# Tokenizer preparation ahead of the embedding sums, earlier key spreads, and exponential table loads placed by hand

**Trace summary.** How to read it: one execution, slowest core, us unless ns; L and a number is a source line. 1 busy time by engine, 2 the same in 40 slices (tenths; PEclk the granted TensorE clock), 3 DMA queues, 4 the chain that set the end, 5 groups by cost and what they waited for, 6 DMA issues and landing times.

```text
span 601.7 us, 13478 instructions
## 1 busy us (share of the span) xinstructions
PE 531.8 (88%) x4812; PEld 429.4 (71%) x4812; DVE 417.9 (69%) x1139; ACT 282.2 (47%) x548; POOL 321.1 (53%) x350
## 2 busy tenths in 40 slices
PE   0569999998999999999977899986998899999997
PEld 0247767686767767686643476665998699999996
DVE  3766867677677866677784368887885867676774
ACT  2215454344534453343621355763466465556563
POOL 6738144751559235760551345963565556666664
PEclk9979999999999999999997989997898999999998
DMA  8200001000100001000010001310042256465660
GB/s 258 87 2 15 3 6 49 13 0 0 29 24 13 0 4 48 0 0 0 0 52 1 1 1 54 91 31 1 0 85 66 79 124 138 111 137 119 134 132 20
DMA packets 23720, 29.01 MB, mean 48 GB/s; under 512 B 3777, under 2 KB 21729, under 8 KB 23554
## 3 DMA queue, kind: packets, MB, share of 16 engines
q1 hardware_dynamic: 21762, 26.37, 18.0%
q10 hardware_dynamic: 1600, 1.52, 0.8%
q0 software_dynamic: 320, 0.63, 0.3%
HBM read 27.21 MB, written 1.30 MB: 47 GB/s over the span
## 4 chain that ended last, share of the span: by engine, by line
PE 67%; DVE 12%; POOL 8%; issue 8%; ACT 4%; DMA 0%; POOLq 0%; DVEq 0%; ACTq 0%; SPq 0%
PE ps L488 7%; PE ps L1307 6%; PE ps L1417 5%; PE ps L1416 5%; PE ps L1418 5%; PE ps L532 4%; PE ps L515 4%; PE ps L1274 4%; PE ps L1460 3%; PE ps L1457 3%; PE ps L1458 2%; PE ps L506 2%; POOL k_exp L672 2%; PE ps L736 2%; POOL x_tok L844 2%
## 5 line engine op out<-in xcount | busy, mean ns | idle before, releaser
L945 POOL TENSOR_TENSOR hg_lo<-qT,hg_hi 128x384 fp32r<-128x384 f32 (+1 forms) x102 | 102.1, 1001 | 71.4 <-ACT hg_hi L1152 64.5
L672 POOL TENSOR_TENSOR k_exp<-kT,const 128x512 f32<-128x512 f32 x80 | 82.7, 1060 | 62.2 <-PE ps L494 22.3
L1144 ACT ACTIVATE qT<-ps 128x384 f32<-128x384 f32 (+1 forms) x102 | 49.3, 484 | 69.0 <-PE ps L1418 69.0
L1416 PE MATMUL ps<-h_hi,w_lo 128*128 128x384 f32 (+1 forms) x204 | 70.3, 345 | 0.3 <-POOL h_lo L933 0.2
L1417 PE MATMUL ps<-h_hi,w_hi 128*128 128x384 f32 (+1 forms) x204 | 68.9, 338 | 0.0
L1418 PE MATMUL ps<-h_lo,w_hi 128*128 128x384 f32 (+1 forms) x204 | 68.7, 337 | 0.0
L715 POOL TENSOR_TENSOR veps<-mv,eps_t 128x3 f32<-128x3 f32 (+2 forms) x36 | 7.3, 204 | 106.6 <-DVE mv L701 106.4
L604 ACT ACTIVATE probsT<-ps 128x512 f32<-128x512 f32 (+2 forms) x58 | 37.4, 645 | 55.6 <-PE ps L515 46.9
L642 DVE TENSOR_REDUCE neg_max<-ps 128x8 f32<-128x512 f32 (+2 forms) x58 | 40.8, 704 | 30.0 <-PE ps L494 22.2
L1874 DVE TENSOR_TENSOR qT<-qT,ps 128x384 f32<-128x384 f32 (+1 forms) x102 | 55.6, 545 | 6.0 <-ACT qT L1144 1.4
L488 PE MATMUL ps<-k_exp,qT 128*64 128x256 f32 x384 | 53.3, 399 | 4.8 <-POOL k_exp L672 2.8
(11 more groups left out here) (204 smaller groups left out, 1224.2 us busy)
## 6 DMA issues: line engine op xcount, KB each, us to landing
ctxT<-gate_rows SPq DMA_DIRECT2D x60, 192.0 KB, 3.2
probsT<-gate_rows SPq DMA_DIRECT2D x20, 192.0 KB, 3.4
w_stage<-in_w_exp SPq DMA_DIRECT2D x17, 192.0 KB, 2.6
w_t<-in_w SPq DMA_DIRECT2D x8, 256.0 KB, 2.7
out_tokens<-x_tok SPq DMA_DIRECT2D x6, 192.0 KB, 3.2
patches<-in_patches SPq DMA_DIRECT2D x1, 1024.0 KB, 9.7
w_qkv_t<-in_w_qkv SPq DMA_DIRECT2D x4, 192.0 KB, 2.4
row<-in_row SPq DMA_DIRECT2D x4, 192.0 KB, 3.3
```

The costliest lines, as they stand in the source:

```text
L672: nc.gpsimd.tensor_tensor(kview(b), kT[:, col:col + MAIN].unsqueeze(1).broadcast_to([P, NH, MAIN]), head_mask.unsqueeze(2).broadcast_to([P ...
L945: nc.gpsimd.tensor_tensor(hg_lo[:, r % 2, 0:n], hg_t[:, r % 2, 0:n], hg_hi[:, r % 2, 0:n].bitcast(F32), ALU.subtract).then_inc(hglo_sb, 1)
L1144: nc.scalar.activation(silu_t[:, r % 2, 0:n], ps[:, r % 2, 0:n], ACT.Silu).then_inc(silu_sb, 1)
L1416: nc.tensor.matmul(dst, w_lo[:, e, w * D:(w + 1) * D], x_hi, start=start, stop=False)
```

**Timings so far.**

| what | value |
|---|---|
| median of 3 runs | 602.75 us |
| the profiled execution | 603.5 us |
| span of the profile | 601.7 us |
| busy: TensorE, VectorE, GpSimd, ScalarE | 88%, 69%, 53%, 47% |
| mean granted TensorE clock | 0.969 |
| chain that ended last: PE, DVE, POOL, ACT, issue | 67%, 12%, 8%, 4%, 8% |
| in_patches, 1024 KB: issue to landing | 9.7 us |
| a table load of ScalarE | 1.28 us |
| embedding sum of the first group starts | 13.94 us |
| preparation: noise; first pair of weights and bias, with what they waited; second pair and bias; sum | 0.42; 3.91 and 0.21; 0.60 and 0.21; 0.69 us |
| table load ahead of the joint attention | 345.64 us, 1.28 us long; its first scores end near 348.1 us |

**Reference program.**

```python
img = tokenizer(x)        # noisy linear: w + sw * (f(eps_out) outer f(eps_in)); gate * tanh(softplus) * inner; W3; + position
t = item_emb[x_txt] + pos_emb[:77]
for l in range(4):        # text encoder, 8 heads of 16, causal
    t = t + attention(layer_norm(t)) @ Wo[l] + bo[l]
    t = t + gelu(layer_norm(t) @ W1[l] + b1[l]) @ W2[l] + b2[l]
h = concat([img, layer_norm(t)], axis=1)
h = h + joint_attention(layer_norm(h))       # semi-local mask, gated by silu(out) * u
h = h + mixture_of_experts(layer_norm(h))    # 16 experts, top 3, and a shared one
```

**Change tried.** It has three parts. The tokenizer preparation on VectorE (noise, tok_sw, tok_bn, tok_w, with its wait for five transfers, the patches among them) moves from behind the first norms to ahead of the embedding sums. On GpSimd, in each text layer, the addition of the output bias and the wait for all key groups move from batch 1 to batch 4, so batches 0 to 3 are spread once the first group's keys are there; the joint attention's image keys wait for the two image groups alone. On ScalarE an exponential of one element stands at the head of each text layer and ahead of the joint projections, and a wait for `s_zero` at 5 (counted up by GpSimd's memsets, that of v_pair last) stands ahead of the loop.

```diff
@@ GpSimd, text layers
-                    if b == 1:
+                    if b == 4:
                         pool.wait_ge(xn_ready, norm_no(l, NG))
                         pool.wait_ge(s_row, l * 16 + 16)
                         nc.gpsimd.tensor_tensor(x_tok[:, IMG_TILES:, :], x_tok[:, IMG_TILES:, :],
...
@@ GpSimd, joint attention
                 if b == 0:
-                    pool.wait_ge(k_sb, LAYERS * NG + NA)
+                    pool.wait_ge(k_sb, LAYERS * NG + NI)
...
@@ ScalarE
+            act.wait_ge(s_zero, 5)
             with act.Fori(0, LAYERS) as l:
+                nc.scalar.activation(table_carrier[:], eps_t[0:1, 0:1], ACT.Exp)
                 act.wait_ge(s_vec, l * 16 + 16)
...
             base = LAYERS * 2 * NG
+            nc.scalar.activation(table_carrier[:], eps_t[0:1, 0:1], ACT.Exp)
             act.wait_ge(s_joint, 48)
@@ VectorE
+            dve.wait_ge(noise_ready, 1)
+            dve.wait_ge(s_tokin, 16 * 5)
+            link(nc.vector.tensor_tensor(noise[:], noise_root[:], noise_sign[:], ALU.mult))
+            for m in range(2):
+                for h in range(2):
+                    nc.vector.scalar_tensor_tensor(
+                        tok_sw[:, m, h, :], tok_sw[:, m, h, :], noise[:, 2 * m + h:2 * m + h + 1],
+                        noise[:, 6 + m * D:6 + (m + 1) * D], ALU.mult, ALU.mult)
+                last = nc.vector.scalar_tensor_tensor(tok_bn[:, m:m + 1], tok_b[:, 2 * m + 1:2 * m + 2],
+                                                      noise[:, 4 + m:5 + m], tok_b[:, 2 * m:2 * m + 1],
+                                                      ALU.mult, ALU.add)
+            link(last)
+            nc.vector.tensor_tensor(tok_w[:], tok_w[:], tok_sw[:], ALU.add).then_inc(tokw_ready, 1)
             dve.wait_ge(s_pos, 32)
             for g, (t0, nt) in enumerate(TXT_GROUPS):
                 dve.wait_ge(s_gather[g], 16 * nt)
...
             for g in (1, 2):
                 norm_apply(dve, TXT_GROUPS[g], g + 1)
 
-            dve.wait_ge(noise_ready, 1)
-            dve.wait_ge(s_tokin, 16 * 5)
...
             dve.wait_ge(s_joint, 48)
```

**Predicted.** The prediction took TensorE to bound the text layers (88% busy). Its terms gave 602.75 + 3.5 - 2.4 + 5.4 = 609.2 us, taken as 608.0 because the collision was an estimate, range 603.5 to 612.0.

**After the run.** Change in run time: +1.2%.

The changed kernel takes 610.09 us (median of 4 runs, 607.55 to 611.29) against 602.77 us before: a ratio of 1.0119, 95% interval 1.0101 to 1.0137. It is 7.3 us slower. The profiled execution of the changed kernel took 611.29 us, the longest of its four.

A forecast was written before the change was run, and what follows sets the result against it.

The forecast's parts named there:

- The net cost of the first layer: First layer: first hT 11.5 us later, less what TensorE's stall and lower clock give back; net +3.5 us.
- the earlier keys: Text layers: spreading keys 2 and 3 early saves about 0.6 of TensorE's 0.70 us wait, -2.4 over four layers.
- the start of hT: First layer: ScalarE waits for v_pair's memset, so the first hT falls near 32.8 instead of 21.24 us.
- what the lost stall gives back: First layer: TensorE's 6.16 us stall at L1189 behind the preparation, plus about 2 us run at a lower clock.
- spreads against x_norm: Layers 2 to 4: if x_norm slips through between two back-to-back spreads, three spreads cost some 1.8 us more.
- the collision: Layers 2 to 4: key spreads against VectorE's x_norm deliver qT later to TensorE, +1.8 x 3 = +5.4 us.
- Table and image keys: Table loads in the layers and ahead of the joint attention, and early image spreads: both 0.

**Why the prediction was right.**

The main cause of the 7.3 us has two parts, each shown by a run that took away that part alone. In the first layer ScalarE waits for a memset that a late start of VectorE has pushed back; with that wait at the small memsets the kernel took 604.1 us instead of 610.09. In layers 2 to 4 GpSimd's key spreads hold up the norms on VectorE; with the second spread held back until the norms were done it took 603.49. With both edits it took 598.48 us, 4.2 less than the kernel before.

- **First layer: a wait on the wrong event, behind a transfer.** The tokenizer preparation was put ahead of the embedding sums, where it waits for the patches; ScalarE was made to wait, for a one-element exponential, for a memset that GpSimd does after the last of the first norms. The prediction chained these and was right in kind: the patches landed at 18.7 us (18.0 forecast), the memset ended at 32.2 (31.3), the first hT came at 33.76 us (32.8) instead of 21.24. Neither step cost anything without the other. With the wait at the small memsets alone the second layer started at 95.41 us, and with the preparation put back instead (602.46 us in all) at 95.83, against 98.27 in the kernel before and 102.87 in the changed one: the kernel before already had a stall of 6.16 us behind the preparation, and neither run has it.
- **The size of that term.** The net cost of the first layer was forecast as 3.5 us (its parts, 11.5 less 6.16 and 2, give 3.3) less 0.6 for the earlier keys, 2.9; the trace shows 4.60 (12.52 us of later hT less 7.92 of a shorter layer). Two steps were short: the start of hT by 1.0 us, and what the lost stall gives back, 5.39 us from the first hT to the second values (8.35 instead of 13.74) where 6.16 was counted. TensorE's first matmuls, which now started late, took longer: the first values 1.87 us instead of 1.04. The profile gives a granted clock of 1.00 for these matmuls in both kernels, so it does not show why.
- **Layers 2 to 4: spreads against x_norm.** The prediction was that back-to-back key spreads on GpSimd would let x_norm on VectorE through one at a time. The three x_norm of the last group took 3.06 us instead of 1.57, 1.5 more where 1.8 was forecast. With the spread of batch 1 held until that x_norm was done, and nothing else changed, the kernel took 603.49 instead of 610.09 us, and x_norm 1.57 us again. The Trainium skill, "SBUF — State Buffer", section "Who interferes with whom", says that VectorE and GpSimd share a port pair, held for a whole instruction, and that tensor_scalar can need it; the 3.06 us beside four spreads of about 1 us agree. The same section of the Trainium skill says that a VectorE instruction with at most one SBUF input, outside the modes that use both ports, does not contend; the additions of the bias values to the queries, which read PSUM, took 0.60 us beside GpSimd's 2.88 us addition and 0.62 us with GpSimd idle (at 116.18 us), which agrees too.
- **The size of that term.** Forecast was +1.8 less 0.6 per layer, 3.6 us over three layers; the trace shows +2.31, +2.35 and +0.78. At the full clock (layer 4) the price is 1.5 less 0.7 us, under the forecast; in layers 2 and 3 TensorE's clock fell behind the longer waits and added 1.5 us each, which the prediction had not priced.
- **The gain.** Forecast was 0.6 us per layer from TensorE's wait for the keys of the second scores. The wait of 0.70 us is gone, and with the collision taken away layers 2 to 4 took 0.7 us less each than in the kernel before.
- **Table and image keys.** Both were forecast at nothing. In the second layer the load now ends at 99.85 us, and ScalarE then idles 2.81 us ahead of hT, which waits for TensorE as it did before; with every load in place and the two causes taken away the kernel was faster than before. The image keys were spread at 330.47 us, 25 us ahead of the scores that need them. They stretched three x_norm there too (3.05 us instead of 0.86), but TensorE took these up only at 338.39 us and waited 2.0 us for k_joint before and after.

The total, 608.0 forecast and 610.09 measured, is nearer than its terms, and that is luck: the terms add up to 6.5 us, which the prediction lowered to 5.25 only because the collision was an estimate; in the profiled execution the layers lost 10.0 us, and 2.2 us came back in the later stages.

**What to carry to other kernels.**

Before work is moved ahead, look at what its own waits are for: here 2.6 us of preparation took a wait for a 1 MB transfer with it to the head of the start, and a one-element instruction took a wait for the last of five memsets, where it needed the second. On GpSimd "earlier" is not free for VectorE: place a run of large elementwise instructions where VectorE reads PSUM or idles, not beside a short chain from SBUF that TensorE waits for; one added wait was worth 6.6 us here.

**What the runs showed of the hardware.**

TensorE's clock did not follow the length of its last wait alone. These are the windows of the changed kernel's trace that begin at the second values of layers 2, 3 and 4; in all three TensorE had waited 0.7 us for x_norm and then 1.23 us for qT (columns: stretch and its length, busy time of PE, PEld, DVE, ACT and POOL, granted clock, DMA share, GB/s).

```profile
111.60:117.60 6.00, 5.99 (x37) 4.75 (x37) 2.00 (x3) 0.77 (x2) 1.94 (x1) 0.72 0.00 0
...
182.70:188.70 6.00, 6.00 (x36) 4.68 (x36) 2.00 (x3) 0.73 (x2) 1.93 (x1) 0.72 0.00 0
253.80:258.30 4.50, 4.47 (x37) 3.52 (x37) 2.00 (x3) 0.77 (x2) 1.98 (x1) 1.00 0.00 0
```

The same matmuls took 6.0 us where the granted clock fell (0.72 on average, part of the stretch at 1.2 GHz) and 4.5 us where it stayed at 2.4 GHz. So the same waits cost 1.5 us more in some layers and nothing in another. Nor is it bound to the layer: with the preparation put back behind the norms, and the same collision, layer 2 took 69.57 us at a granted clock of 1.00 and layer 3 71.07 us at 0.98. Ahead of the joint attention it went the other way: behind the same wait of 3.31 us as before, six matmuls of 512 columns took 4.35 us instead of 5.14 (granted clock 0.63 instead of 0.53), and the first eight score matmuls 1.08 us instead of 1.84 (1.00 instead of 0.58 over the first scores). These are the larger part of the 2.2 us that came back. The change moved image keys and a table load in this stage, but TensorE's wait for k_joint, 1.96 us, is the same in both; what set the clock there is not shown.

In the traces of both kernels the early matmuls of the execution are slow although the granted clock reads 1.00: the first two of 128x512 took 2.07 us in the first layer and 1.12 in the second. Why is not shown.
